# A GPS graph layer: the aggregation's lead counted in tiles, edge control during the load of x, indices between the row stores

## What was changed

Three things. In `ORDER` the names of the two tiles of a step are exchanged for hot, agg and h, `AHEAD["a"]` becomes 2, and a function `lead` gives the second tile one step less, so that turn `n` of the loop aggregates the second tile of step `n + 1` and then the first tile of step `n + 2`; after turn 22 the lead of both is one step, and turn 22 itself has no first tile. Turn 0 thereby aggregates tile 4, the first of step 2. Second, the loads of `dst` come ahead of those of x, the two row fetches that find the segment ends come ahead of all of GpSimd's table work, their evaluation on VectorE comes first and after the first group of the norm, and the groups of the norm become 8, 16 and 25 tiles. Third, the indices of tiles 4 and 5 are loaded between and right behind the stores of the normalised rows; before, those of tile 4 came after all seven stores.

```diff
--- before.py
+++ after.py
@@ -57,7 +57,7 @@
 NORM_EPS = 1e-6
 LB = 8
 LBATCHES = (TILES - 1) // LB
-LN_GROUPS = [(0, 8), (8, 16), (16, 32), (32, TILES)]
+LN_GROUPS = [(0, 8), (8, 24), (24, TILES)]
 LN_MOST = max(b - a for a, b in LN_GROUPS)
 MAGIC = 0x5F3759DF
 G_CHAIN = 32
@@ -338,31 +338,42 @@
 
 
 
-        ORDER = ["trans", "split", "l1 0", "gelu 0", "hot 0 0", "combT", "combcopy", "q", "loadxn", "qexp", "l1 1",
+        ORDER = ["trans", "split", "l1 0", "gelu 0", "hot 1 0", "combT", "combcopy", "q", "loadxn", "qexp", "l1 1",
                  "gelu 1", "bias2", "store", "accbias", "gin1", "l2 0", "norm", "relu", "recip", "l1 2", "add 0",
-                 "gelu 2", "hot 0 1", "l1 3", "gelu 3", "l2 1", "spread", "l1 4", "add 1", "norm2", "qsplit",
-                 "gelu 4", "l2 2", "add 2", "hot 0 2", "agg 0 0", "loadxa", "out", "ln2", "agg 0 1", "l2 3", "add 3",
-                 "hot 1 0", "agg 0 2", "l2 4", "h 0", "tok", "l1 5", "tokT", "gelu 5", "toksplit", "add 4", "l1 6",
-                 "hot 1 1", "hot 1 2", "gelu 6", "agg 1 0", "router", "weigh", "l2 5", "l1 7", "add 5", "agg 1 1",
-                 "l2 6", "agg 1 2", "gelu 7", "add 6", "h 1", "l2 7", "add 7"]
+                 "gelu 2", "hot 1 1", "l1 3", "gelu 3", "l2 1", "spread", "l1 4", "add 1", "norm2", "qsplit",
+                 "gelu 4", "l2 2", "add 2", "hot 1 2", "agg 1 0", "out", "ln2", "agg 1 1", "l2 3", "add 3",
+                 "hot 0 0", "agg 1 2", "l2 4", "h 1", "loadxa", "tok", "l1 5", "tokT", "gelu 5", "toksplit", "add 4", "l1 6",
+                 "hot 0 1", "hot 0 2", "gelu 6", "agg 0 0", "router", "weigh", "l2 5", "l1 7", "add 5", "agg 0 1",
+                 "l2 6", "agg 0 2", "gelu 7", "add 6", "h 0", "l2 7", "add 7"]
         STAGE = {"a": ("loadxa", "hot", "agg", "h"), "p": ("loadxn",),
                  "g": ("trans", "split", "q", "qexp", "gin1", "relu", "norm", "recip", "spread", "norm2", "qsplit",
                        "out", "ln2", "tok", "tokT", "toksplit", "router", "weigh"),
                  "m": ("combT", "combcopy", "bias2", "accbias", "l1", "gelu", "l2", "add", "store")}
         STAGE = {key: stage for stage, keys in STAGE.items() for key in keys}
-        AHEAD = {"a": 1, "p": 1, "g": 0, "m": -1}
+        AHEAD = {"a": 2, "p": 1, "g": 0, "m": -1}
         LOOP_FROM = 2
         BESIDE_STEPS = 2
         TURNS = (STEPS - 1 - AHEAD["a"] - LOOP_FROM) // 2
+        TAIL_FROM = LOOP_FROM + 2 * TURNS
+
+        def lead(key, arg, n):
+
+            ahead = AHEAD[STAGE[key]]
+            second = key in ("hot", "agg", "h") and arg[0] == "1"
+            if STAGE[key] == "a" and (second or (isinstance(n, int) and n > TAIL_FROM)):
+                ahead -= 1
+            return ahead
 
         def main_program(eng, stage_fn):
 
             def step(n, u):
                 for name in ORDER:
                     key, *arg = name.split()
-                    ahead = AHEAD[STAGE[key]]
+                    ahead = lead(key, arg, n)
                     s = n + ahead
                     if isinstance(n, int) and not (BESIDE_STEPS if STAGE[key] == "a" else 0) <= s < STEPS:
+                        continue
+                    if isinstance(n, int) and n == TAIL_FROM and ahead == AHEAD["a"]:
                         continue
                     stage_fn(key, s, [int(n) for n in arg], (u + ahead) % 2)
 
@@ -371,7 +382,7 @@
             with eng.Fori(0, TURNS) as turn:
                 for b in range(2):
                     step(turn * 2 + (LOOP_FROM + b), b)
-            for n in range(LOOP_FROM + 2 * TURNS, STEPS + 1):
+            for n in range(TAIL_FROM, STEPS + 1):
                 step(n, n % 2)
 
 
@@ -478,6 +489,9 @@
                 for source, to in staged(n):
                     sp.dma_start(to, source).then_inc(s_wload[n % 2], 16)
 
+            sp.dma_start(d_cur, dst_d[0:P * CHUNKS].rearrange("(p c) -> p c", p=P)).then_inc(s_dst, 16)
+            sp.dma_start(d_next, dst_d[1:P * CHUNKS + 1].rearrange("(p c) -> p c", p=P)).then_inc(s_dst, 16)
+            sp.dma_start(d_last, w["last_dst"].broadcast_to([TILES, CHUNKS])).then_inc(s_dst, 16)
             for half in range(2):
                 cut_ = slice(half * LB // 2, (half + 1) * LB // 2)
                 sp.dma_start(lx[:, cut_, :], ln_batch(x_d, 0)[:, cut_]).then_inc(s_lx[half], 16)
@@ -488,10 +502,11 @@
 
             sp.wait_ge(s_lzero, 1)
             sp.dma_start(ln_x(LBATCHES), ln_batch(x_d, LBATCHES)).then_inc(s_lx[LBATCHES + 1], 16)
-            sp.dma_start(d_cur, dst_d[0:P * CHUNKS].rearrange("(p c) -> p c", p=P)).then_inc(s_dst, 16)
-            sp.dma_start(d_next, dst_d[1:P * CHUNKS + 1].rearrange("(p c) -> p c", p=P)).then_inc(s_dst, 16)
-            sp.dma_start(d_last, w["last_dst"].broadcast_to([TILES, CHUNKS])).then_inc(s_dst, 16)
             load_w(0)
+            sp.wait_ge(s_ctlchain, CTL_CHAIN)
+            sp.dma_start(ctl_d, ctl_i[0:TILES, :]).then_inc(s_ctlo, 16)
+            sp.wait_ge(s_ctlo, 16)
+            sp.dma_start(control[:, :, :], ctl_d.rearrange("(o t) c -> o t c", o=1)).then_inc(s_ctl, 16)
             for b in range(LBATCHES + 1):
 
                 last = b == LBATCHES
@@ -503,12 +518,6 @@
                     load_w(1)
                 elif b == 2:
                     load_w(2)
-                elif b == 4:
-
-                    sp.wait_ge(s_ctlchain, CTL_CHAIN)
-                    sp.dma_start(ctl_d, ctl_i[0:TILES, :]).then_inc(s_ctlo, 16)
-                    sp.wait_ge(s_ctlo, 16)
-                    sp.dma_start(control[:, :, :], ctl_d.rearrange("(o t) c -> o t c", o=1)).then_inc(s_ctl, 16)
             sp.wait_ge(s_most, 1)
 
             def start_of(tile):
@@ -567,10 +576,11 @@
             for b in range(LBATCHES + 1):
                 wait_tile(sp, s_mt, LB * b - LB // 2)
                 sp.dma_start(ln_batch(xn_d, b), ln_x(b)).then_inc(s_xst[b], 16)
-                if b in (2, 3):
-                    indices(b, 1, b % 2)
+                if b in (2, 3, 4):
+                    indices(b, b // 2, b % 2)
             sp.dma_start(wo[:, :, :], w["wo"].rearrange("(k p) n -> p k n", p=P)).then_inc(s_wo, 16)
-            pair_program(sp, indices, 2, 2)
+            indices(5, 2, 1)
+            pair_program(sp, indices, 2, 3)
 
 
         @block.gpsimd
@@ -615,17 +625,15 @@
                 pool.tensor_tensor(out=ltab[:, b % 2, t, 1, :], in0=lx[:, tile, :], in1=ltab[:, b % 2, t, 0, :],
                                    op=ALU.subtract).then_inc(s_llo, 1)
 
+            pool.wait_ge(s_ctlchain, CTL_CHUNKS)
+            for n in range(2):
+                pool.indirect_dma_start(
+                    out=d_row[:, n, :], out_offset=None, in_=dst_d[0:(CHUNKS + 1) * P].rearrange("(c p) -> c p", p=P),
+                    in_offset=bass.IndirectOffsetOnAxis(ap=row_i[0:TILES, n:n + 1].bitcast(U32), axis=0),
+                    bounds_check=CHUNKS, oob_is_err=False).then_inc(s_row[n], 16)
             for tile in range(TILES):
                 table_lo(tile)
-                if tile == 3 * LB + 2:
-
-                    pool.wait_ge(s_ctlchain, CTL_CHUNKS)
-                    for n in range(2):
-                        pool.indirect_dma_start(
-                            out=d_row[:, n, :], out_offset=None, in_=dst_d[0:(CHUNKS + 1) * P].rearrange("(c p) -> c p", p=P),
-                            in_offset=bass.IndirectOffsetOnAxis(ap=row_i[0:TILES, n:n + 1].bitcast(U32), axis=0),
-                            bounds_check=CHUNKS, oob_is_err=False).then_inc(s_row[n], 16)
-                elif tile == 4 * LB - 1:
+                if tile == 4 * LB - 1:
                     weight_lo(0)
                 elif tile == 5 * LB - 1:
                     weight_lo(1)
@@ -1247,7 +1255,8 @@
                 dve.scalar_tensor_tensor(out=lnm[:, first:stop], in0=lmv[:, first:stop, 0], scalar=-1.0, in1=lrs[:, first:stop],
                                          op0=ALU.mult, op1=ALU.mult).then_inc(s_lrs, 1)
 
-            between = {2: [control_chunks], 3: [small_values, control_edges, control_most]}
+            between = {0: [control_edges], 2: [small_values, control_most]}
+            control_chunks()
             for tile in range(*LN_GROUPS[0]):
                 tile_stats(tile)
             for n, (first, stop) in enumerate(LN_GROUPS):
```

## The computation

```python
# x [6250,256]; src, dst [106250], dst sorted; everything float32
xn = layernorm(x)
agg = segment_sum(xn[src], dst, 6250)              # gather 106250 rows, sum them by target node
gnn = relu(((1 + eps) * xn + agg) @ W1 + b1) @ W2 + b2
q, k = elu(xn @ wq + bq) + 1, elu(xn @ wk + bk) + 1;  v = xn @ wv + bv      # 8 heads of 32
mix = (q @ (k^T v) / (q . sum(k) + 1e-6)) @ wo + bo                          # per head, over all nodes
x = x + gnn + mix
t = layernorm(x)                                    # tokens of the feed-forward part
p = softmax(t @ router_w^T); top 2 of 8 experts, weights renormalised -> combine [6250,8]
y = t + sum_e combine[:, e] * (gelu(t @ w1[e] + b1[e]) @ w2[e] + b2[e])
out = x + y
```

## Where the time went without the edit

| what | value |
|---|---|
| time, median of 3 (lowest to highest) | 1348.86 us (1340.8 to 1350.05) |
| the profiled execution's own time | 1343.01 us |
| its span in the profile | 1340.9 us |
| TensorE busy | 1178.1 us, 88% of the span |
| VectorE / ScalarE / GpSimd busy | 945.3 / 706.0 / 889.2 us |
| GpSimd, gathers of L636 | 882 of them, busy 845.5 us, 959 ns each |
| mean granted TensorE clock | 0.971 of full speed |

### Its profile

How to read it: one execution, slowest core, us unless ns; L and a number is a source line. 1 busy time by engine, 2 the same in 40 slices (tenths; PEclk the granted TensorE clock), 3 DMA queues, 4 the chain that set the end, 5 groups by cost and what they waited for, 6 DMA issues and landing times.

```text
span 1340.9 us, 27178 instructions
## 1 busy us (share of the span) xinstructions
PE 1178.1 (88%) x8447; PEld 1027.0 (77%) x8447; DVE 945.3 (71%) x3259; ACT 706.0 (53%) x1462; POOL 889.2 (66%) x958
## 2 busy tenths in 40 slices
PE   0079995899899999899998998998999989999997
PEld 0067774788788888788887887887888878887887
DVE  6756654678758867677787677776876776778664
ACT  3866552554555456355654564555455534654554
POOL 3867737067777777777777777777777777777200
PEclk9999996799989999899999999999999989999999
DMA  8476634134444444444444444444444434444200
GB/s 281 154 240 181 190 95 122 25 107 123 129 130 122 124 135 136 122 120 138 129 129 123 137 128 128 121 138 129 121 130 135 130 112 133 130 126 127 59 12 12
DMA packets 109904, 169.69 MB, mean 127 GB/s; under 512 B 31369, under 2 KB 81271, under 8 KB 109814
## 3 DMA queue, kind: packets, MB, share of 16 engines
q0 software_dynamic: 42400, 115.71, 30.2%
q10 hardware_dynamic: 31120, 29.30, 7.0%
q1 hardware_dynamic: 36294, 23.75, 5.9%
HBM read 149.49 MB, written 19.20 MB: 126 GB/s over the span
## 4 chain that ended last, share of the span: by engine, by line
POOL 40%; PE 33%; issue 17%; DVE 5%; DMA 2%; ACT 2%; POOLq 0%; SPq 0%; ACTq 0%; DVEq 0%
POOL ring L636 38%; PE bank L952 9%; PE bank L965 9%; PE bank L886 6%; PE bank L919 5%; PE bank L929 1%; POOL ring L615 1%; DMA ring<-table_scratch,idx_stage 1%; PE bank L1077 1%; DMA lx<-in_x 1%; PE bank L978 1%; DVE onehot L1273 1%; DVE lstat L1236 1%; PE bank L906 1%; PE bank L1012 1%
## 5 line engine op out<-in xcount | busy, mean ns | idle before, releaser
L636 POOL DMA_INDIRECT ring<-table_scratch,idx_stage x882 | 845.5, 959 | 334.1 <-issue 272.5
L965 PE MATMUL bank<-we,wkv 128*128 128x256 f32 (+1 forms) x2352 | 336.3, 293 | 9.3 <-DVE wkv L1344 7.3
L965 PEld LDWEIGHTS bank<-we,wkv 128*128 128x128 f32 (+1 forms) x2352 | 302.8, 192 | 26.7 <-issue 10.5
L952 PE MATMUL bank<-tokT,we 128*128 128x256 f32 (+1 forms) x2400 | 317.8, 283 | 0.0
L952 PEld LDWEIGHTS bank<-tokT,we 128*128 128x128 f32 x2400 | 296.5, 190 | 0.0
L886 PE MATMUL bank<-ring,onehot 128*128 128x512 f16 x882 | 220.3, 388 | 32.6 <-DMA ring<-table_scratch,idx_stage 22.6
L1344 DVE TENSOR_TENSOR wkv<-bank,wkv 128x512 fp32r<-128x512 f32 (+1 forms) x200 | 135.1, 676 | 131.7 <-ACT wkv L785 129.8
L779 ACT ACTIVATE bank<-bank,be 128x256 f32<-128x256 f32 (+1 forms) x400 | 160.3, 439 | 72.3 <-PE bank L952 71.8
L1385 DVE SCALAR_TENSOR_TENSOR area<-bank,comb,area 128x256 f32<-128x256 f32 (+1 forms) x392 | 168.9, 471 | 12.0 <-PE bank L965 11.8
L886 PEld LDWEIGHTS bank<-ring,onehot 128*128 128x128 f16 x882 | 76.3, 99 | 115.2 <-issue 21.6
L1273 DVE TENSOR_SCALAR onehot<-iota_h,dst_rel 128x128 f16<-128x128 f16 x882 | 159.5, 276 | 3.5
(11 more groups left out here) (149 smaller groups left out, 1485.3 us busy)
## 6 DMA issues: line engine op xcount, KB each, us to landing
ring<-table_scratch,idx_stage POOLq DMA_INDIRECT x882
area<-xn_scratch ACTq DMA_DIRECT2D x48, 256.0 KB
table_scratch<-ring SPq DMA_DIRECT2D x6, 1024.0 KB, 5.0
xn_scratch<-lx SPq DMA_DIRECT2D x6, 1024.0 KB, 5.9
area<-in_x ACTq DMA_DIRECT2D x24, 256.0 KB
out<-area ACTq DMA_DIRECT2D x24, 256.0 KB
lx<-in_x SPq DMA_DIRECT2D x5, 1024.0 KB, 14.3
stage_w<-in_we ACTq DMA_DIRECT2D x12, 256.0 KB, 3.2
```

The source lines that it names most:

```text
L636: pool.indirect_dma_start(out=ring[:, u, j, :].bitcast(F32), out_offset=None, in_=table_d.bitcast(F32), in_offset=bass.IndirectOffsetOnAxi ...
L952: last = pe.matmul(tokens(halves(bank_), s)[:, half], weight[:, wp, k, half * P:(half + 1) * P], tokens(act_parts[:, ap], s)[:, k], start= ...
L965: last = pe.matmul(halves(bank_)[0:r, t, :], act_parts[:, ap, k, t * P:t * P + r], weight[:, wp, k, :], start=n == 0, stop=n == len(pairs) ...
```

## On the chip

The kernel now needs 2.8% more time.

The changed kernel takes 1380.93 us (median of 3, 1378.51 to 1382.66) against 1348.86 us. The two medians stand 1.024 to 1; the recorded ratio of the runs is 1.028, 95% interval 1.024 to 1.033, and the text goes by that. The forecast was 1319 us.

A forecast was written before the change was run, and what follows sets the result against it. GpSimd's gathers were taken to bound the loop. Filled gap time (22.5 us plus about 3), edge control (0 to 3) and the end (up to 10), limited by TensorE, were taken as 30 us: 1349 to 1319 us, range 1303 to 1337.

The forecast's parts named there:

- GpSimd is the bound in the loop: Loop: 160 gathers fill 200 us, so a two-tile step takes 45.0 us, while TensorE has work for 42.8 us.
- Gap time that a gather fills is time gained: Ahead of the loop: tile 6 gathered in GpSimd's 40.3 us gap, later gathers one tile further on, 22.5 us plus about 3.
- Up to 10 us less work follows at the end: End of the run: the last tile's matmuls stand later in their turn, so less work follows them, up to 10 us.
- TensorE can't gain much more than its 22.6 us of waits: Limit on the gain: TensorE waits 22.6 us for gathered rows and can gain little beyond that and some clock.
- The edge control and the indices: Prologue: edge control moved forward gains 0 to 3 us; earlier indices fill the 16.9 us gap but add little.
- The strongest way to the other side: Prologue and loop: table starts 10 to 15 us later, TensorE swallows the loop's gain, 1356 us; slower by over 1%: 0.04.

## Review

### Why the prediction was wrong

The forecast was 1319 us (1303 to 1337) and faster with a chance of 0.87; the time was 1380.93 us, 1.028 times that before (1.024 to 1.033).

**What made the kernel slower was not in the prediction at all.** Its sum has terms for GpSimd's gathers, for the prologue, for the end and for TensorE's work; ScalarE's queue has none, and no reason is given. With three tiles of lead, `xa` (the tile's own rows) has to be reloaded after the second tile's `h` of the same turn, so the name `loadxa` moved in `ORDER` to directly ahead of `tok`, the activation that writes the normalised tokens. ScalarE's queue then stands at that transfer until VectorE has done `h`, and `tok` starts 3.98 us after `gnm`, the value it needs, instead of 0.19 us. TensorE waits for it 2.65 us in each of 23 turns (61.0 us in all), and the clock granted in most turns is 0.96. With the reload moved behind the token split, and nothing else altered ("the mended kernel" from here on), the waits were 1.2 us and the kernel took 1341.55 us, 0.9963 of the kernel before (0.9936 to 0.9991). With the old lead and a wait and a transfer put ahead of `tok`, it took 1.0237 times the time before (1.0193 to 1.0281). So this place in the queue is the main cause: with it the change costs 2.8%, without it nothing, and by itself it costs 2.4%. The wait by itself is the smaller part: without a transfer it cost about 1% (1.0088 with the old lead, 1.0106 with the new). The 0.5 us of issue behind it took the loss to 2.4%, as GpSimd's pace then had no slack left. That the last 0.4% belong to the last 0.4 us of delay is not shown; the intervals overlap. Of the 62 us between the forecast and the measured time some 39 are this place (1380.93 against 1341.55 us), and the other 23 are gain that did not come.

**"GpSimd is the bound in the loop" was right for the kernel before, and the change ended it.** Before, GpSimd gathers back to back, 36 gathers in 45.4 us a turn, while TensorE by itself needs 43.9 us: the mended kernel with 17 gathers a tile instead of 18 took 0.9743 of the time before, and its turns 43.9 us. (The prediction put TensorE's need at 42.8 us, its busy time; it also waits: with 17 gathers 19.6 us for VectorE, and 14.5 us for which the profile shows no releaser.) In the changed kernel the turns are 47.4 us, GpSimd waits for TensorE, and in the twenty turns of the loop behind its first, TensorE is busy 28.7 us longer for the same matmuls than in the kernel with 17 gathers and idle 42.0 us longer. Two fifths of the distance to TensorE's own pace are thus clock.

**"Gap time that a gather fills is time gained" failed.** This was the step from which the gain came, some 25 of the 30 us. The gathers did move: in the changed kernel tile 6 started at 248 us instead of 274 and tile 7 at 274.5, and in the mended kernel the last gather was issued at 1235.0 us instead of 1250.7. But the end came no earlier: 108 us follow the last gather instead of 89 (the prediction read 88). The lead is no stock that the loop can spend; every turn now asks for a tile further on. A loop at GpSimd's pace waits in turn n until the first tile of step n + 2 is there, where it waited for the second tile of step n + 1. GpSimd is one tile ahead and is asked for one tile more, and the turns take 45.6 us as before (45.4). The mended kernel is worth 0.9963, and the prologue's part with the old lead already gives 0.9956, so nothing is left for the lead. That the turns of the mended kernel begin no earlier is read from the traces (the turn behind the twenty starts at 1188.4 us, before 1181.4). That the pace of the gathers is the reason is what the run with fewer of them shows.

**"Up to 10 us less work follows at the end" was right for the work and no gain in time.** The last aggregation matmul ended 60.1 us before the end in the mended kernel and 72.6 us before it in the kernel before. But it ended 47 us behind the last gather and no longer 17, so the gathers had nothing to do with the end any more. From the end of the twenty turns to the end of the run it took 155.1 us against 159.5, 4.4 us less, and the first turn, which took over a tile, was 3.1 us longer (39.5 against 36.4). Against the kernel that has the new prologue and the old lead the same holds on a larger scale: 13.0 us less at the end, 14.6 us more ahead of it. The tile's aggregation was moved, not saved.

**"TensorE can't gain much more than its 22.6 us of waits" was right as a limit and misleading as a price.** Those waits belonged to the pace of the gathers. In the changed kernel they went to nothing, because a longer wait elsewhere had taken their place; in the mended one they came back as 27.6 us.

**The edge control and the indices: "0 to 3 us".** With the old lead these parts gave 0.9956 (0.9925 to 0.9988), some 6 us with an interval from 2 to 10. The sign was right, the size rather too small. The indices added little, as said: their wait of 16.9 us fell to 0.3 and the wait for the ring grew from 40.3 to 52.4. The strongest way to the other side, a table 10 to 15 us late, did not happen: the first gather started at 79.4 us, before at 78.9.

### What to carry to other kernels

When a diff reorders a list that several engines walk, follow every name that waits, a transfer above all, into the queue of the engine that issues it, and ask what stands behind it: here a transfer whose issue takes 0.4 us but waits for VectorE was put ahead of a 1.1 us activation that TensorE needs, and cost 2.8%. Before, the same transfer was issued 8.5 us ahead of the activation (627.50 against 635.99 us), 19 us after the `h` that it waits for had ended (608.45 us), and TensorE waited for the activation once, 0.7 us. In a loop set by a producer, more lead for the consumer was here paid in at the start and given back at the end; it shortened nothing, as the producer's idle time per turn was next to none already. So look for the pace (here 36 gathers a turn) and not for the gaps ahead of the loop. A delay on an engine that is not the bound is cheap only up to its slack: the first 3 us here cost 0.9 to 1.1%, the next 0.5 us another 1.5%.

### What the runs showed of the hardware

TensorE's granted clock falls in or just after its longer waits. Stretches of 2 us in the mended kernel around a wait of 4.2 us for rows that ends at 736.4 us, and in the changed kernel around a wait of 2.8 us for `tok` that ends at 706.8 us (columns as in the windows above):

```profile
736.00:738.00 2.00, 1.57 (x4) 0.58 (x5) 1.15 (x5) 0.00 (x0) 1.53 (x2) 0.50 0.37 90
...
742.00:744.00 2.00, 2.00 (x11) 2.00 (x11) 1.25 (x10) 1.42 (x5) 1.39 (x3) 0.50 0.26 78
...
746.00:748.00 2.00, 2.00 (x14) 1.46 (x13) 0.84 (x2) 1.41 (x3) 1.52 (x2) 1.00 0.35 86
```

```profile
708.00:710.00 2.00, 2.00 (x11) 2.00 (x11) 1.45 (x3) 1.00 (x2) 1.54 (x2) 0.50 0.39 113
...
712.00:714.00 2.00, 2.00 (x19) 2.00 (x19) 1.92 (x11) 1.28 (x1) 1.70 (x2) 1.00 0.43 117
```

The granted clock was 0.50 (1.2 GHz) and came back to 1.00 (2.4 GHz) between 744 and 746 us after the first wait and between 710 and 712 us after the second, with TensorE busy from the end of the wait on. In the mended kernel one turn in four holds such a wait, is granted 0.90 and takes 46.2 to 47.0 us for the 320 matmul instructions that take 41.9 to 42.6 at 1.00. In the changed kernel a wait of some 2.7 us stands in every turn; sixteen of twenty turns are granted 0.93 or 0.96 and take 43.8 to 45.1 us, and four are granted 1.00 all the same. In the first case the lost clock costs nothing that shows, as the gathers set the pace; in the second it is part of the turn.

A gather of 128 rows mostly occupies GpSimd for 0.95 us with 0.30 us between two, and this is so before and after the change. The Trainium skill, "Perfetto Trace Analysis", section "DMA Instruction — SWDGE (GPSIMD)", says that such an instruction's time in a profile ends with the generation of descriptors and not with the transfer. No run here separates the two; the DMA engines' share was 0.43 to 0.47 in the turns shown of both the kernel with 18 and that with 17 gathers a tile.
